# Between two attention layers: the residual add of three input pieces split over ScalarE and GpSimd, units and values of the second layer placed elsewhere, ones written by DMA

### What is the reference?

```python
# layer 0: 64 channels for q, k, v; ONE softmax over all n*n energies
energy = einsum('bcn,bcm->bnm', q, k)
att = softmax(energy.reshape(b, n * n)).reshape(b, n, n)
x = gamma0 * (Wo @ einsum('bcm,bmn->bcn', v, att) + bo) + x
# layer 1: 32 channels for q and k, 256 for v; a softmax for each query
att = softmax(einsum('bdi,bdj->bij', q, k), axis=-1)
y = gamma1 * einsum('bcj,bij->bci', v, att) + x
```

### What was edited?

Of the eight pieces of layer 1's input, 4, 5 and 6 are no longer made by VectorE. ScalarE scales the projection in place in `prob` (`scale_wo`), GpSimd adds x (`input1` of GpSimd). VectorE makes piece 3 ahead of `low_qk1(0)` instead of after it. The rows of ones are written by a DMA from a wider tile of ones, queued ahead of the second load of x, instead of by a GpSimd memset within layer 0. All first units are issued by the end of piece 6's values; the turn of the rows and the first energies of `chunk1` stand between the tiles of piece 7's values, whose rounding stands between the first two exponentials of layer 1. q and k of piece 7 come one tile of values sooner.

```diff
--- before.py
+++ after.py
@@ -72,19 +72,15 @@
 MOVE_AT = 4
 SHARES_AT = BLOCKS - AHEAD + 6
 FOLD_AT = 2 * P
-ONES_AT = BLOCKS - AHEAD + 2
 WO_AT = {BLOCKS - 18: 0, BLOCKS - 13: 3, BLOCKS - 12: 4, BLOCKS - 8: 5, BLOCKS - 6: 6, BLOCKS - 4: 1, BLOCKS - 2: 2}
 WO_ORDER = list(WO_AT.values()) + [NC - 1]
 WO_BANK = {0: 2, 3: 4, 4: 6, 5: 4, 6: 6, 1: 4, 2: 6, NC - 1: 2}
 WO_MOVE_AT = {BLOCKS - 10: 3, BLOCKS - 8: 4, BLOCKS - 6: 5, BLOCKS - 4: 6}
 WO_SLOT = {3: 0, 4: 1, 5: 2, 6: 3}
 
-X1_ORDER = [0, 1, 2, NC - 1, 3, 4, 5, 6]
-
-
-def x1_count(n):
-
-    return X1_ORDER.index(n) + 1
+
+X1_ON_DVE = [0, 1, 2, NC - 1, 3]
+X1_ON_POOL = [4, 5, 6]
 
 
 
@@ -154,7 +150,7 @@
 
 
 FIRST_UNITS = {n: (1, 1, 1, 1) for n in range(NC)} | {
-    0: (0, 0, 1, 1), 1: (2, 2, 1, 1), NC - 2: (2, 1, 1, 2), NC - 1: (1, 1, 0, 0)}
+    0: (0, 0, 1, 1), 1: (2, 2, 1, 1), NC - 3: (1, 1, 2, 2), NC - 2: (2, 2, 1, 1), NC - 1: (0, 0, 0, 0)}
 
 
 
@@ -257,7 +253,7 @@
         bqk1 = sb("bqk1", [P, 1], F32)
         bv1 = sb("bv1", [P, CT], F32)
         bv1g = sb("bv1g", [P, CT], F32)
-        ones = sb("ones", [P, 1], F32)
+        ones = sb("ones", [P, 2 * N // P], F32)
 
         rmax = sb("rmax", [P, BLOCKS], F32)
         lane_max = sb("lane_max", [P, NC], F32)
@@ -374,7 +370,9 @@
         fold_set = sem("fold_set")
         wo_done = sem("wo_done")
         wo_moved = sem("wo_moved")
-        x1_ready = sem("x1_ready")
+        x1_dve = sem("x1_dve")
+        x1_pool = sem("x1_pool")
+        wo_scaled = sem("wo_scaled")
         p1_xhi = sem("p1_xhi")
         p1_xlo = sem("p1_xlo")
         p1_xlo_first = sem("p1_xlo_first")
@@ -436,6 +434,12 @@
             count = len([j for j in range(n + 1) if values_on_pool(j) == values_on_pool(n)])
             return (p1_vlo_pool if values_on_pool(n) else p1_vlo), count
 
+        def x1_done(n):
+
+            if n in X1_ON_POOL:
+                return x1_pool, X1_ON_POOL.index(n) + 1
+            return x1_dve, X1_ON_DVE.index(n) + 1
+
         def cols(n):
             return slice(n * BANK, (n + 1) * BANK)
 
@@ -458,6 +462,11 @@
             sp.dma_start(w1raw, weights[:, W0:W0 + W1]).then_inc(w1_loaded, 16)
             sp.dma_start(wo0s[:], wo0).then_inc(wo_loaded, 16)
 
+
+            sp.wait_ge(consts_set, 1)
+            sp.wait_ge(s0_energy, BLOCKS)
+            sp.dma_start(ks[K1:K1R, :].bitcast(F32), ones[:]).then_inc(ones_set, 16)
+
             for n in range(NC):
                 sp.wait_ge(*lo_done(last_block((IN_X, n))))
                 sp.dma_start(xs[:, n, :, :], x[:, n, :, :]).then_inc(x_again[n], 16)
@@ -584,7 +593,7 @@
                 pe.wait_ge(wo_loaded, 16)
                 if n == NC - 1:
 
-                    pe.wait_ge(x1_ready, 1)
+                    pe.wait_ge(*x1_done(0))
                 elif n in (5, 6, 1, 2):
 
                     pe.wait_ge(wo_moved, WO_ORDER.index(n) - WO_ORDER.index(5) + 1)
@@ -666,7 +675,7 @@
                 pe.wait_ge(p1_xhi, n + 1)
                 if n == 0:
 
-                    pe.wait_ge(x1_ready, x1_count(1))
+                    pe.wait_ge(*x1_done(1))
 
                     pe.wait_ge(w1_split, 1)
                 if n >= 2:
@@ -690,7 +699,7 @@
 
                 if n < 2:
 
-                    pe.wait_ge(x1_ready, x1_count(2 if n == 0 else NC - 1))
+                    pe.wait_ge(*x1_done(2 if n == 0 else NC - 1))
                 elif n % 2:
 
                     pe.wait_ge(p1_vhi, n - 1)
@@ -713,15 +722,15 @@
 
                             pe.wait_ge(p1_lo, j + 1)
                         first_unit(i, j)
-                    if n == NC - 3 and t == 1:
+                    if n == NC - 3 and t == 0:
                         project_qk1(NC - 1)
-
-            project_qk1(0)
-
-            for n in range(NC):
-                if n + 2 < NC:
-                    project_qk1(n + 1)
-                project_values1(n)
+                    if n == NC - 1 and t == 0:
+                        turn_rows(0, 4)
+                    if n == NC - 1 and t == 2:
+                        pe.wait_ge(rows_in, 1)
+                        pe.wait_ge(unit_free, UNITS)
+                        pe.wait_ge(ones_set, 16)
+                        energies1(0, 0)
 
             def turn_rows(n, bank):
 
@@ -737,6 +746,13 @@
                     last = mm(ps[:, 2 * (u % 2) + j, :], ks[0:K1R, t * P:(t + 1) * P],
                               qs[0:K1R, cols(n)], start=True, stop=True)
                 last.then_inc(s1_energy, 1)
+
+            project_qk1(0)
+
+            for n in range(NC):
+                if n + 2 < NC:
+                    project_qk1(n + 1)
+                project_values1(n)
 
             def attend1(u, n, part, lo, j, k):
                 step = n * PAIRS + u
@@ -758,7 +774,7 @@
             def sum_over_keys(n, bank):
                 pe.wait_ge(sum_halves, n + 1)
                 for q in range(TPC):
-                    last = mm(ps[:, bank, q:q + 1], zacc(n)[:, q * P:(q + 1) * P], ones[:], start=True, stop=True)
+                    last = mm(ps[:, bank, q:q + 1], zacc(n)[:, q * P:(q + 1) * P], ones[:, 0:1], start=True, stop=True)
                 last.then_inc(sum_keys, 1)
 
             products = ((phi, 0), (phi, 1), (plo, 0))
@@ -769,10 +785,23 @@
                     pairs = pairs_of(step)
 
                     spare = 2 * (u % 2)
+                    if step == 0:
+
+                        pe.wait_ge(s1_hi, 1)
+                        for k in range(CT):
+                            for lo in (0, 1):
+                                for j in range(2):
+                                    attend1(u, n, phi, lo, j, k)
+                        pe.wait_ge(*values_done(NC - 1))
+                        energies1(1, 0)
+                        step_pair(pairs[0])
+                        pe.wait_ge(s1_lo, 1)
+                        for k in range(CT):
+                            for j in range(2):
+                                last = attend1(u, n, plo, 0, j, k)
+                        last.then_inc(s1_av, 1)
+                        continue
                     if u + 1 < PAIRS or not final:
-                        if step == 0:
-
-                            pe.wait_ge(*values_done(NC - 1))
                         if step >= 1:
 
                             pe.wait_ge(s1_prob, step)
@@ -822,12 +851,6 @@
                     if len(pairs) == 2:
                         step_pair(pairs[1])
 
-            turn_rows(0, 4)
-
-            pe.wait_ge(rows_in, 1)
-            pe.wait_ge(unit_free, UNITS)
-            pe.wait_ge(ones_set, 1)
-            energies1(0, 0)
             for n in range(QC):
                 chunk1(n, n == QC - 1)
 
@@ -928,7 +951,7 @@
             move_out0(NC - 1)
 
             def input1(n):
-                act.wait_ge(x1_ready, x1_count(n))
+                act.wait_ge(*x1_done(n))
                 if n >= XBUF:
 
                     act.wait_ge(p1_v, n - XBUF + 1)
@@ -967,18 +990,29 @@
                 act.wait_ge(z_differ, n - SUMMED + 1)
                 nc.scalar.activation(unit_share[:], unit_share[:], ACT.Exp).then_inc(z_share, 1)
 
+            def scale_wo(n):
+                act.wait_ge(scale_set, 1)
+                act.wait_ge(wo_moved, list(WO_SLOT).index(n) + 1)
+                nc.scalar.activation(prob[:, WO_SLOT[n], :], prob[:, WO_SLOT[n], :], ACT.Identity,
+                                     scale=gscale0[:, n:n + 1]).then_inc(wo_scaled, 1)
+
             input1(0)
             input1(1)
+            scale_wo(X1_ON_POOL[0])
             round_qk1(0)
             input1(2)
+            scale_wo(X1_ON_POOL[1])
             for n in range(NC):
                 if n + 2 < NC:
                     round_qk1(n + 1)
+                if n == 0:
+                    scale_wo(X1_ON_POOL[2])
                 if n == NC - 3:
                     round_qk1(NC - 1)
                 if n + 3 < NC:
                     input1(n + 3)
-                round_values1(n)
+                if n + 1 < NC:
+                    round_values1(n)
 
             def insert_rows(n):
                 act.wait_ge(rows_t, n + 1)
@@ -994,6 +1028,8 @@
                 banks = ps[:, 2 * (u % 2):2 * (u % 2) + 2, :]
                 nc.scalar.activation(phi[:, u % SLOTS, :].rearrange("p (k n) -> p k n", k=2),
                                      banks, ACT.Exp).then_inc(s1_hi, 1)
+                if step == 0:
+                    round_values1(NC - 1)
                 if step >= SLOTS:
 
                     act.wait_ge(s1_lo, step - SLOTS + 1)
@@ -1066,14 +1102,6 @@
                     settled(pool)
                     nc.gpsimd.tensor_scalar(phi[:, i % SLOTS, :], ring(i), 1.0, 0.0,
                                             ALU.mult, ALU.add).then_inc(hi_pool, 1)
-                if i == ONES_AT:
-
-                    pool.wait_ge(s0_energy, BLOCKS)
-                    pool.wait_ge(*hi_done(max(j for j in range(i) if hi_on(j) == ON_POOL)))
```

(23 more changed lines are left out.)

### What did one profiled run look like?

The page is one execution under the profiler, slowest core; times in us unless marked ns, Lnnn a source line. Parts: engine busy times, 40 slices in busy tenths (PEclk is TensorE's granted clock), DMA queues, the critical chain, the costliest instruction groups (busy, mean ns, idle before and its releaser), DMA issues.

```text
span 620.6 us, 7119 instructions; the slowest of 8 cores (618.5 to 620.6 us)
## 1 busy us (share of the span) xinstructions
PE 582.1 (94%) x2510; PEld 455.0 (73%) x2510; DVE 500.0 (81%) x629; ACT 487.2 (78%) x663; POOL 270.4 (44%) x124
## 2 busy tenths in 40 slices
PE   4998999999999999997998989899999999998996
PEld 3776777777777777765666878687788878886885
DVE  3798999999999999999889886867666778775334
ACT  4886999999999999998966545355788878885652
POOL 0862466656565666665225615655566610000000
PEclk9999999999999999997998999899999999999999
DMA  8200000000000000008100000000010001202000
GB/s 247 78 2 1 0 1 0 3 0 1 0 2 0 1 0 2 1 20 213 39 1 1 1 1 0 1 1 1 0 18 1 1 0 35 51 18 51 2 0 35
DMA packets 5364, 12.86 MB, mean 21 GB/s; under 512 B 1232, under 2 KB 1488, under 8 KB 5328
## 3 DMA queue, kind: packets, MB, share of 16 engines
q1 hardware_dynamic: 5328, 12.40, 7.6%
HBM read 10.29 MB, written 2.11 MB: 20 GB/s over the span
## 4 chain that ended last, share of the span: by engine, by line
PE 50%; ACT 30%; DVE 10%; issue 8%; DMA 1%; POOL 1%; SPq 0%; DVEq 0%; POOLq 0%
PE ps L743 27%; ACT phi L894 14%; ACT xs L886 6%; ACT ring_values L886 5%; PE ps L737 4%; PE ps L649 4%; PE ps L506 3%; PE ps L575 3%; ACT prob L886 3%; PE ps L556 2%; PE ps L595 2%; PE ps L702 2%; DVE plo L1349 2%; DVE xs L1251 1%; DVE first_neg L1257 1%
## 5 line engine op out<-in xcount | busy, mean ns | idle before, releaser
L575 PE MATMUL ps<-phi,v_low 128*128 128x512 f32 x256 | 108.6, 424 | 11.3 <-POOL plo L1081 7.3
L995 ACT ACTIVATE phi<-ps 128x1024 fp32r<-128x1024 f32 x64 | 65.6, 1025 | 65.8 <-PE ps L737 65.7
L1349 DVE TENSOR_TENSOR plo<-prob,phi 128x1024 fp32r<-128x1024 f32 x64 | 85.0, 1328 | 34.1 <-ACT prob L1002 34.1
L556 PE MATMUL ps<-ks,qs 128*128 128x512 f32 x256 | 102.6, 401 | 1.0 <-DVE v_low L1127 0.8
L575 PE MATMUL ps<-plo,v_low 128*128 128x512 f32 x256 | 102.0, 399 | 0.0
L556 PE MATMUL ps<-v_low,qs 128*128 128x512 f32 x256 | 101.2, 395 | 0.0
L1263 DVE TENSOR_REDUCE unit_neg<-ps 128x1 f32<-128x1024 f32 x48 | 58.7, 1223 | 47.6 <-PE ps L649 47.6
L1113 POOL TENSOR_TENSOR att<-att,prob 128x1024 f32<-128x1024 f32 x30 | 72.3, 2409 | 46.9 <-DVE plo L1349 46.9
L743 PE MATMUL ps<-phi,v_low 128*128 128x512 f32 x256 | 71.9, 406 | 3.7 <-DVE att L1411 1.9
L575 PEld LDWEIGHTS ps<-phi,v_low 128*128 128x128 f32 x256 | 49.0, 191 | 35.8 <-POOL plo L1081 17.9
L743 PE MATMUL ps<-phi,v_high 128*128 128x512 f32 x256 | 69.9, 396 | 0.0
(11 more groups left out here) (148 smaller groups left out, 1161.3 us busy)
## 6 DMA issues: line engine op xcount, KB each, us to landing
xs<-x_in SPq DMA_DIRECT2D x16, 512.0 KB, 6.2
y_out<-xs SPq DMA_DIRECT2D x8, 256.0 KB, 2.0
att<-z_dram SPq DMA_DIRECT2D x4, 256.0 KB, 5.9
att<-w_parts SPq DMA_DIRECT2D x1, 384.0 KB, 12.9
att<-w_parts SPq DMA_DIRECT2D x1, 256.0 KB, 5.4
wo0s<-w_o SPq DMA_DIRECT2D x1, 128.0 KB, 12.5
ident<-identity SPq DMA_DIRECT2D x1, 64.0 KB, 7.7
z_dram<-rzg SPq DMA_DIRECT2D x4, 2.0 KB, 2.5
```

The source lines that it names most:

```text
L556: last = mm(dst[:, j, :], qs[:, t * P:(t + 1) * P], k0[:, cols(n)], start=k0 is ks, stop=k0 is k0lo)
L575: last = mm(ps[:, n % 2, :], v0[:, 2 * u + j, :], part[:, i % SLOTS, j * BANK:(j + 1) * BANK], start=u == 0 and j == 0 and part is phi, st ...
L995: nc.scalar.activation(phi[:, u % SLOTS, :].rearrange("p (k n) -> p k n", k=2), banks, ACT.Exp).then_inc(s1_hi, 1)
L1349: nc.vector.tensor_tensor(plo[:, u % SLOTS, :], prob[:, u % SLOTS, :], phi[:, u % SLOTS, :].bitcast(F32), ALU.subtract).then_inc(s1_lo, 1)
```

### How fast was the old version?

| what | value |
| --- | --- |
| time, median of 3 runs | 621.66 us (621.44 to 621.87) |
| the profiled execution: its own time / its span | 622.41 us / 620.6 us |
| TensorE busy | 582.1 us (94%) |
| VectorE / ScalarE / GpSimd busy | 500.0 (81%) / 487.2 (78%) / 270.4 us (44%) |
| last matmul of layer 0's attention to gamma's scale set | 315.7 to 316.4 us |
| projections and first units of layer 1 | about 317.8 to 369 us |
| granted TensorE clock, 285 to 290 us and 290 to 295 us | 0.64 and 0.67 |
| granted TensorE clock, 295 to 330 us | 1.00 |
| granted TensorE clock, 330 to 340 us and 370 to 375 us | 0.83 and 0.68 |

### What was expected?

TensorE was taken to set the end nearly everywhere, so its waits between the layers counted, with VectorE the limit in the projections. 621.7 - 2.5 - 4 - 1 = 614.2 us, range 610.5 to 618.5 us.

### Did it help?

New time over old: 0.9911, so faster.

The changed kernel took 616.62 and 617.28 us where the kernel before took 621.44 to 622.64 us: the ratio is 0.9911 (95% interval 0.9894 to 0.9928), some 5.5 us faster. The forecast was 614.2 us. The profiled execution took 616.62 us, its slowest core spanned 614.8 us (before: 622.41 and 620.6 us).

What follows compares the result with a forecast made beforehand.

Steps and rivals of the forecast that it cites:

- The memset, 2.5 us counted: Layer 0: without GpSimd's 3.51 us memset, which overlaps VectorE's 3.03 us cast, TensorE's 3.24 us wait should go; gain 2.5 us.
- The first half of the reason: Layer 0, at the memset of ones: TensorE's 3.24 us wait for the low part should go without the memset.
- The second half: Same blocks of layer 0: ScalarE is nearly full and can only win back the 2.36 us it sat idle for TensorE.
- The inputs, 4 us counted: Projections, VectorE the limit: three adds leave it, some 6 us, against about 1 us first-unit delay and later GpSimd; gain 4 us.
- The turn, 1 us counted: Around the first energies: piece 7's values partly fill TensorE's 0.78 and 0.53 us waits and the exponential's gaps; gain 1 us.
- Layer 1's steps behind the turn stay as they are: Layer 1 after the turn: no change claimed, so no term in the sum.

### Why was the prediction right and where it was wrong?

The forecast was 614.2 us, 7.5 us less than before, as 2.5 for the memset, 4 for the inputs and 1 for the turn. The measured gain is 5.5 us. The direction and the first two terms were right, the third had the wrong sign, and one gain of 2.9 us was not seen. That the total came within 3 us of the forecast is in part luck: the unseen gain is as large as what was lost at the turn.

**The main cause of the measured gain** is that VectorE no longer makes three of the eight inputs. With the ones written by DMA and the three inputs made by ScalarE and GpSimd, and the rest as before, the kernel took 615.8 to 616.6 us (ratio 0.9890); with the ones alone 619.2 to 620.7 us (0.9954). The difference, 0.0064 of 622 us, is 4.0 us, and the trace has it at one place: the median time from the softmax's scale to q and k of piece 6 falls from 37.6 to 33.7 us. The ones give 2.9 us by the same reckoning. The rest of the change (first units, q and k of piece 7, order of the turn) takes 1.3 us back (0.0021), which the intervals, 0.9876 to 0.9905 without it and 0.9894 to 0.9928 with it, do not tell from nothing.

- *The memset, 2.5 us counted.* The prediction said that TensorE's wait of 3.24 us would go, and that ScalarE could only win back the 2.36 us in which it sat idle. The ones alone gave 0.0046 of 622 us, 2.9 us, and the scale is set 2.2 us sooner. The first half of the reason failed: TensorE's wait did not go, it went from 3.24 us to 2.4 us in three parts. The second half holds. Over twelve blocks around the memset (attention matmuls of block 106 to those of block 118) ScalarE idled 2.2 to 3.0 us before and 0.6 us with the ones by DMA, and the stretch became 1.7 to 2.7 us shorter, depending on the core. In the changed kernel ScalarE is busy 5.00 of 5 us from 285 to 290 us, so it has no more to give. The clock, which had fallen on five cores behind the long wait and now stays at 1.00, did not decide it: on the other three it had stayed at 1.00, TensorE waited a second time, and the stretch became 2.2 us shorter. This is TensorE of the kernel before on one of the three (timeline of core 4):

```profile
287.64 0.50 PE L575 MATMUL ps<-phi,v_low 128*128 128x512 f32 x1 [3.24 <-DVE plo L1225]
...
292.50 0.50 PE L575 MATMUL ps<-phi,v_low 128*128 128x512 f32 x1 [1.39 <-DVE plo L1225]
```

The Trainium skill, "SBUF — State Buffer", section "Who interferes with whom", says that a cast on VectorE that uses both port pairs and a GpSimd instruction exclude each other for a whole instruction. The trace agrees: the cast that started 1.03 us into the memset ended 0.55 us behind the memset's end (281.64 + 3.51 = 285.15 us, 282.67 + 3.03 = 285.70 us); without the memset the same cast takes 0.69 us.

- *The inputs, 4 us counted.* 3.9 us by the trace, for three operations that had taken VectorE 5.5 us (1.28, 2.89 and 1.29 on the slowest core; the prediction had some 6). GpSimd, busy 10.00 and 9.50 us in the two windows of ten between 320 and 340 us, became nearly the limit, as said, and TensorE waits 1.1 us for it. Part of the 3.9 us is the clock's: with the ones alone changed it still fell on four cores between 330 and 340 us, to 0.66, and with the inputs moved it stays at 1.00 on all eight; the stretch became 4.4 us shorter on those four cores and 3.5 us on the others.
- *The turn, 1 us counted: the step that failed.* The prediction said that values of piece 7 would fill part of TensorE's waits there, and that units issued closer together would eat part of the gain. Up to the first attention matmul the changed kernel lost 2.9 us there (18.1 to 21.0 us) instead of gaining. The cause is one line that the prediction did not weigh: q and k of piece 7 one tile sooner. Two groups of q and k stand together, VectorE idles 1.43 and 1.63 us for lack of units, then its work comes in a heap; TensorE waits 1.64 us for it, and on every core its clock falls in 355 to 365 us, to between 0.58 and 0.82 in the lower of the two windows of 5 us. With this line alone put back VectorE's second idle stretch is 0.26 us and TensorE's wait 0.38, the stretch to the first attention matmul takes 18.2 us and the kernel 613.2 to 614.9 us (ratio 0.9863). But 18.2 us is also what the old order took, and the 24.1 us from there to the exponential of step 7 are what the kernel with ones and inputs alone took: the 1 us that filling the waits was to bring is not there even without the costly line.
- *"Layer 1's steps behind the turn stay as they are": the other step that failed.* In steps 5 and 10 of layer 1 TensorE computes two extra pairs of energy tiles for the next chunk of queries instead of one (the double pair), of which VectorE takes the maxima. From the exponential of step 7 to that of step 8 the kernel before takes 7.25 us, the changed one 4.38, on all eight cores: 2.9 us that no term held. The runs show which part brings it: with all of the change but the new order at the turn the median is still 7.23 us. The heart of the stall is in the kernel before (timeline of core 5: start us, us, instruction, idle before; `plo` is VectorE's low part, `v_high` GpSimd's low values of piece 6):

```profile
381.76 1.22 DVE L1349 TENSOR_TENSOR plo<-prob,phi 128x1024 fp32r<-128x1024 f32 x1
...
385.42 2.40 POOL L1087 TENSOR_TENSOR v_high<-att,v_high 128x1024 fp32r<-128x1024 f32 x1
...
385.49 3.40 DVE L1349 TENSOR_TENSOR plo<-prob,phi 128x1024 fp32r<-128x1024 f32 x1
...
389.96 2.50 DVE L1349 TENSOR_TENSOR plo<-prob,phi 128x1024 fp32r<-128x1024 f32 x1
...
397.21 1.10 PE L649 MATMUL ps<-ks,qs 96*128 96x512 f32 x2 [1.71 <-DVE unit_neg L1263]
...
398.11 2.77 PE L743 MATMUL ps<-phi,v_low 128*128 128x512 f32 x6
```

GpSimd starts 0.07 us ahead of VectorE, whose low part then ends 1.07 us behind GpSimd's: it waited for the whole operation. VectorE is over 2 us late and stays so, since the next low parts meet GpSimd's sums (2.50 us each). At the double pair TensorE waits 1.71 us and then runs six matmuls in 2.77 us instead of 1.56. With that GpSimd operation alone moved four steps later, in the kernel with ones and inputs changed, the stall left step 7 (4.38 us) and came again at the next double pair, as a wait of 1.54 us, so the operation is its cause; that kernel was not clearly faster (614.8 to 615.9 us) than the one without the move (615.8 to 616.6). In the changed kernel (timeline of core 5) the order of the two is the other way round:

```profile
375.72 2.52 DVE L1382 TENSOR_TENSOR plo<-prob,phi 128x1024 fp32r<-128x1024 f32 x1
...
383.07 2.30 DVE L1382 TENSOR_TENSOR plo<-prob,phi 128x1024 fp32r<-128x1024 f32 x1
...
384.24 3.38 POOL L1115 TENSOR_TENSOR v_high<-att,v_high 128x1024 fp32r<-128x1024 f32 x1
...
387.58 9.26 POOL L1149 TENSOR_TENSOR att<-att,prob 128x1024 f32<-128x1024 f32 x3
```

VectorE meets GpSimd's sums already in the first steps, and when the low values come VectorE's operation is running first and it is GpSimd whose operation takes 3.38 us instead of 2.40; TensorE then waits only 0.38 us at the double pair. That the new first step brings this phase about is read from the traces. It was not isolated further than to the turn's order as a whole. The Trainium skill, "SBUF — State Buffer", section "Who interferes with whom", says that a VectorE instruction with two inputs in SBUF contends with a GpSimd instruction that reads SBUF, and that the order of issue decides who blocks. The trace agrees: both orders are seen here, with 3.40 us on one side and 3.38 us on the other.

By the medians over the cores of the two profiled executions the changed kernel wins 2.5 us up to the scale, 4.3 to q and k of piece 6, loses 2.9 to the first attention matmul, and wins 0.1 to step 7, 2.9 from step 7 to 8 and 0.6 to the end. The sum is 7.5 us, but the metric is the slowest core. On two of the eight cores of the changed kernel the clock fell once more near 560 us, for 1.5 us, and one of them is the slowest; so its span is 5.8 us shorter and not 7.2, as the median core's is. In the other execution of 617.28 us the median core took 613.7 us, against 612.5 here, so a part of the 7.2 us belongs to this one execution.

### What carries over to other kernels?

Work taken off the limiting engine pays where the trace shows that engine as the limit; here 3.9 us came for three operations that had taken VectorE 5.5 us together. Before moving matmuls that give the consumer nothing to do yet (here q and k of the last piece), see what the consumer lives on meanwhile: an engine that idles first and gets a heap afterwards costs the producer a wait, and that wait can cost the clock. And where VectorE and GpSimd both read SBUF in step, look at which of them starts first: one extra GpSimd operation at the wrong moment made VectorE late for three steps, and moving it four steps later only moved TensorE's wait to the next heavy step.

### What did the runs show of the hardware?

The same wait can lower the clock on some cores and not on others. At the start of the last chunk of queries every core of the changed kernel waits; here are core 5 and core 2 (timeline of TensorE):

```profile
557.05 1.17 PE L759 MATMUL ps<-phi,v_low 128*128 128x512 f32 x4 [1.87 <-DVE att L1446]
...
558.83 1.91 PE L759 MATMUL ps<-phi,v_low 128*128 128x512 f32 x4
```

```profile
555.96 1.16 PE L759 MATMUL ps<-phi,v_low 128*128 128x512 f32 x4 [1.86 <-DVE att L1446]
...
557.44 1.08 PE L759 MATMUL ps<-phi,v_low 128*128 128x512 f32 x4
```

After waits of 1.87 and 1.86 us core 5 runs the later four matmuls in 1.91 us and core 2 in 1.08; the step takes 6.91 and 5.34 us. In the kernel before all eight cores took 5.34 to 5.36 us. In the same step one core took 6.89 us with ones and inputs alone, three took 6.90 or 6.91 with q and k of piece 7 put back, and four 6.89 to 6.91 with the low values four steps later. In the stall of step 7 it is the same: with ones and inputs changed, six cores took 7.23 to 7.27 us, and two whose clock stayed at 1.00 took 5.69 and 5.72. So of those 7.25 us about 1.5 are the clock's. Differences of 1.5 us on the slowest core can thus come without any difference in the waits.
